# Pre-norm attention plus mixture of experts on eight cores: load order, layer-norm places, one spare piece and the slot-position products

## The diff under test

Six edits. (1) The two bias columns `bq`, `bk` are loaded ahead of the 16 tiles of `x`; the gate's weights get a semaphore of their own, waited for before the output projection; VectorE waits for the biases at their first use and no longer before the first layer norm. (2) The second layer norm has eight places, four of them in a region that holds attention's data before. (3) The last piece of the first `W1` is loaded when every `xn` store has landed and every transpose is done. (4) The slot positions take 16 products with a broadcast operand, where there were 136. (5) In the block loop the spare piece 0 for block b+2 is issued ahead of the wait for the scatter's landing and of the gather of `out` rows. (6) Within attention, `weighted_values` comes before one part of a projection, and the first block's token copy comes before the three copies to `SW`.

```diff
 def sync_prog(e):
     e.dma_start(b2f[:], b2_d).then_inc(S.b2_in, 16)
+    e.dma_start(bq_sb[:], bq_d).then_inc(S.consts, 16)
+    e.dma_start(bk_sb[:], bk_d).then_inc(S.consts, 16)
     for ts in range(4):
         e.dma_start(XI[ts][:], x_d[ts * 128:(ts + 1) * 128]).then_inc(x_in[ts // 2], 16)
...
-    e.dma_start(bq_sb[:], bq_d).then_inc(S.consts, 16)
-    e.dma_start(bk_sb[:], bk_d).then_inc(S.consts, 16)
...
-                        LN4[:, (ts % 4) * 1024:(ts % 4 + 1) * 1024]).then_inc(xn_out[ts % 4], 16)
+                        ln8(ts)).then_inc(xn_out[ts % 8], 16)
 def pool_prog(e):
...
-                    gwT_d.rearrange("(c p) e -> p c e", p=128)).then_inc(S.castc, 16)
+                    gwT_d.rearrange("(c p) e -> p c e", p=128)).then_inc(S.gw_in, 16)
...
-        for i in range(1, NPC):
+        for i in range(1, NPC - 1):
             e.wait_ge(S.wo_mm, 5 * i)
             first_w1(i)
+        for k in range(8):
+            e.wait_ge(xn_out[k], 32)
+        e.wait_ge(S.xt_tr, NTS)
+        first_w1(NPC - 1)
...
-        for r in range(4):
-            e.wait_ge(xn_out[r], 4 * NTS)
...
                 load_w2(b, 3)
+                if after:
+                    e.wait_ge(sw_mv[0], b + 1)
+                    load_w1_ahead(b + 2, 0)
                 e.wait_ge(S.y_out, 16 * b)
...
             gather_rows(b)
             if after:
-                for i in range(NSW):
+                for i in range(1 if b else 0, NSW):
                     e.wait_ge(sw_mv[i], b + 1)
                     load_w1_ahead(b + 2, i)
 def pe_prog(e):
-        e.wait_ge(S.castc, 32)
+        e.wait_ge(S.castc, 16)
...
+            if g >= LAG:
+                weighted_values(g - LAG)
             if n is not None and s % 4 == 2:
                 project(n, 6, NDC)
-            if g >= LAG:
-                weighted_values(g - LAG)
...
         e.wait_ge(S.wot_in, 16)
+        e.wait_ge(S.gw_in, 16)
...
         for ts in range(NTS):
-            for to in range(ts + 1, NTS + 1):
-                m = e.matmul(POS[:, to * 8:(to + 1) * 8], ones1[:], SELB[:, ts * 8:(ts + 1) * 8],
-                             start=False, stop=(ts == NTS - 1), skip_group_check=True)
+            later = NTS - ts
+            m = e.matmul(POS[:, (ts + 1) * 8:(NTS + 1) * 8].rearrange("p (t e) -> p t e", e=E), ones1[:],
+                         SELB[:, ts * 8:(ts + 1) * 8].unsqueeze(1).broadcast_to([128, later, E]),
+                         start=False, stop=(ts == NTS - 1), skip_group_check=True)
 def dve_prog(e):
         def chunk_evict(n):
...
+            if n == 0:
+                e.wait_ge(S.consts, 32)
...
         def v_evict(v):
+            if v == 0:
+                e.wait_ge(S.pool_ones, 4)
+                e.wait_ge(S.bv_in, 16)
...
-        e.wait_ge(S.consts, 32)
-        e.wait_ge(S.pool_ones, 4)
-        e.wait_ge(S.bv_in, 16)
...
+        copy_tokens(0)
         e.wait_ge(S.w1s, 16 * NPC)
...
-        copy_tokens(0)
 def act_prog(e):
...
-                if t >= 4:
-                    e.wait_ge(S.xt_tr, t - 3)
-                    e.wait_ge(xn_out[t % 4], 16 * (t // 4))
-                e.activation(LN4[:, (t % 4) * 1024:(t % 4 + 1) * 1024], X[t][:], AF.Identity,
+                if t >= 8:
+                    e.wait_ge(S.xt_tr, t - 7)
+                    e.wait_ge(xn_out[t % 8], 16 * (t // 8))
+                if t == 4:
+                    e.wait_ge(S.ctx_ev, 2 * 4 * NPAIR)
+                e.activation(ln8(t), X[t][:], AF.Identity,
```

More of the change, by code:

```diff
@@ L88 @@
     "xr2_in0", "xr2_in1", "xr2_in2",
-    "consts", "castc", "eps", "pool_ones",
+    "consts", "castc", "gw_in", "eps", "pool_ones",
     "ln_stats", "ln_aggr", "ln_sqrt", "ln_recip", "ln_rstd", "ln_apply", "ln_trans", "ln_copy",
@@ L96 @@
     "bo_in", "bo_add", "wot_in", "wo_mm", "x_upd", "l2_stats", "l2_aggr", "l2_sqrt", "l2_recip", "l2_rstd",
-    "l2_apply", "xn_out0", "xn_out1", "xn_out2", "xn_out3", "x_out0", "x_out1", "x_out2", "x_out3", "xt_tr", "xt_cp", "g_mm", "iotas", "e24_in", "b1_in", "b2_in",
+    "l2_apply", "xn_out0", "xn_out1", "xn_out2", "xn_out3", "xn_out4", "xn_out5", "xn_out6", "xn_out7", "x_out0", "x_out1", "x_out2", "x_out3", "xt_tr", "xt_cp", "g_mm", "iotas", "e24_in", "b1_in", "b2_in",
     "b2_prep", "b2t_in", "rte", "rte_exp", "rte_pos", "vals", "tab_op", "tab_mm", "tab_set", "tab_w", "xg_zero",
@@ L196, in build_program @@
     X = [x_at(f"X{ts}", (176 + 4 * ts) * KB if ts < 4 else 4 * (ts - 4) * KB + (512 if ts >= XPRE else 0)) for ts in range(NTS)]
-    LN4 = at("LN4", [128, 4 * 1024], BF16, 48 * KB + 512)
+    LN8 = (at("LN8a", [128, 4 * 1024], BF16, 48 * KB + 512), at("LN8b", [128, 4 * 1024], BF16, 112 * KB))
     XLN2 = at("XLN2", [128, 2 * 1024], BF16, 56 * KB + 512)
@@ L288, in build_program @@
     x_out = (S.x_out0, S.x_out1, S.x_out2, S.x_out3)
-    xn_out = (S.xn_out0, S.xn_out1, S.xn_out2, S.xn_out3)
+    xn_out = (S.xn_out0, S.xn_out1, S.xn_out2, S.xn_out3, S.xn_out4, S.xn_out5, S.xn_out6, S.xn_out7)
     xg_in = (S.xg_in0, S.xg_in1)
@@ L319, in pslot, with ln8 @@
         return (g % PSLOTS[h]) * 1024
+    def ln8(ts):
+        return LN8[ts // 4 % 2][:, ts % 4 * 1024:(ts % 4 + 1) * 1024]
     def p1_slot(n):
@@ L790, in pe_prog @@
                 for c in range(NDC):
-                    o = (ts % 4) * 1024 + c * 128
-                    t = e.transpose(psT2[ts % 2][:, c * 128:(c + 1) * 128], LN4[:, o:o + 128], identb[:])
+                    t = e.transpose(psT2[ts % 2][:, c * 128:(c + 1) * 128], ln8(ts)[:, c * 128:(c + 1) * 128], identb[:])
                 t.then_inc(S.xt_tr, 1)
```

## What the kernel has to compute

```python
x = x + attn(layernorm(x), Wq, bq, Wk, bk, Wv, bv, Wo, bo, rel_bias)   # 16 heads of 64, relative bias clipped at 128
x = x + moe(layernorm(x), gate_w, w1, b1, w2, b2)
# moe: probs = softmax(x @ gate_w.T); top 2 of 8 experts per token;
#      y = sum_k p_k * (relu(x @ w1[e_k] + b1[e_k]) @ w2[e_k] + b2[e_k])
# x: (8, 2048, 1024) float32; w1: (8, 1024, 4096); w2: (8, 4096, 1024)
```

## The kernel as it stood

| what | us |
|---|---|
| median of 3 runs (lowest, highest) | 2269.88 (2264.59, 2285.4) |
| the profiled execution, its time | 2271.24 |
| its span, slowest of 8 cores (fastest core) | 2269.7 (2174.5) |
| TensorE busy in it | 1866.7 (82%) |
| the first block's first matmuls (L845) start at | 925.63 |
| `WV`, 2048 KB, from issue to landing | 33.8 |
| `gw_sb`, 16 KB, from issue to landing | 47.5 |
| DMA share in 780 to 820, 820 to 846, 846 to 870, 870 to 911, 911 to 925 | 0.94, 1.03, 1.05, 0.98, 1.04 |
| the same in 940 to 955 | 0.03 |
| the chain's pieces `DMA W<-w,widx` at 1031.92 and `DMA W<-w2b,widb` at 1090.61 | 34.46 and 34.58 |

### One profiled run, no edit

The page is one execution under the profiler, slowest core; times in us unless marked ns, Lnnn a source line. Parts: engine busy times, 40 slices in busy tenths (PEclk is TensorE's granted clock), DMA queues, the critical chain, the costliest instruction groups (busy, mean ns, idle before and its releaser), DMA issues.

```text
span 2269.7 us, 45348 instructions; the slowest of 8 cores (2174.5 to 2269.7 us)
## 1 busy us (share of the span) xinstructions
PE 1866.7 (82%) x16422; PEld 1117.9 (49%) x16559; DVE 950.9 (42%) x1489; ACT 983.1 (43%) x1877; POOL 666.6 (29%) x605
## 2 busy tenths in 40 slices
PE   0978888888887773798798897878977987978998
PEld 0433222232222332576476576565765755756765
DVE  1766676667766655432233233132332322323331
ACT  0549988889989432222132133121322312322322
POOL 1000121212113620543233342323422422324441
PEclk9999999999999995799999998989988998989999
DMA  8255688777768399517817748377385286682100
GB/s 221 76 57 73 93 112 108 112 121 112 115 118 172 109 217 202 116 44 136 212 32 150 214 90 207 105 151 228 75 172 153 58 149 188 128 217 64 30 5 1
DMA packets 100749, 280.51 MB, mean 124 GB/s; under 512 B 49295, under 2 KB 49423, under 8 KB 93240
## 3 DMA queue, kind: packets, MB, share of 16 engines
q0 software_dynamic: 80928, 234.58, 52.5%
q1 hardware_dynamic: 19608, 43.02, 6.6%
HBM read 1241.06 MB, written 77.25 MB: 581 GB/s over the span
## 4 chain that ended last, share of the span: by engine, by line
PE 45%; DMA 28%; issue 13%; DVE 7%; ACT 5%; SPq 2%; POOL 1%; DVEq 0%; ACTq 0%; POOLq 0%
PE p_ps L845 15%; PE p_ps L867 14%; DMA W<-w,widx 12%; DMA W<-w2b,widb 8%; PE PV L751 5%; ACT PH L1338 4%; PE VA L694 3%; PE PJ L663 2%; PE SR L730 2%; DVE PH L1041 2%; DMA rd<-RCP 2%; DMA DEN<-U 2%; DVE U L1062 1%; DMA xn<-LN 1%; DMA bk_sb<-bk_c 1%
## 5 line engine op out<-in xcount | busy, mean ns | idle before, releaser
L1375 ACT ACTIVATE HID<-p_ps,b1x 128x128 bf16<-128x128 f32 x1248 | 354.4, 369 | 1022.8 <-PE p_ps L845 875.2
L845 PE MATMUL p_ps<-XT,W 128*128 128x128 bf16 x9984 | 608.9, 225 | 100.1 <-DMA W<-w,widx 71.7
L845 PEld LDWEIGHTS p_ps<-XT,W 128*128 128x128 bf16 x9984 | 593.2, 101 | 117.3 <-issue 108.1
L867 PE MATMUL p_ps<-W,HID 128*128 128x512 bf16 x2418 | 548.4, 384 | 56.1 <-DMA W<-w,widx 35.2
L1338 ACT ACTIVATE PH<-SR,BIAS 128x1024 bf16<-128x1024 f32 x512 | 531.5, 1116 | 77.0 <-PE SR L730 45.9
L867 PEld LDWEIGHTS p_ps<-W,HID 128*128 128x128 bf16 x2496 | 242.5, 99 | 362.0 <-issue 87.2
L1245 DVE COPY W<-SW 128x8192 bf16<-128x8192 bf16 x114 | 264.3, 2321 | 254.8 <-PE p_ps L845 172.9
L1288 DVE SCALAR_TENSOR_TENSOR XR<-p_ps,TAB,XR 128x512 f32<-128x512 f32 x78 | 55.0, 746 | 702.6 <-PE p_ps L867 486.4
L751 PE MATMUL PV<-PH,VT 128*65 128x512 bf16 x1024 | 270.3, 388 | 61.6 <-DVE U L1062 60.0
L481 POOL TENSOR_TENSOR CTX<-U,RB 64x512 bf16<-64x512 f32 x64 | 88.7, 1386 | 459.0 <-DMA RB<-rd 457.1
L751 PEld LDWEIGHTS PV<-PH,VT 128*65 128x65 bf16 x1024 | 103.3, 112 | 208.8 <-issue 133.3
(11 more groups left out here) (181 smaller groups left out, 1115.7 us busy)
## 6 DMA issues: line engine op xcount, KB each, us to landing
w2b<-w POOLq DMA_DIRECT2D x42, 1024.0 KB, 15.7
W<-w POOLq DMA_DIRECT2D x8, 2048.0 KB, 24.9
XI<-x SPq DMA_DIRECT2D x16, 512.0 KB, 26.4
RB<-rd SPq DMA_DIRECT2D x64, 128.0 KB, 7.1
out<-X SPq DMA_DIRECT2D x16, 512.0 KB, 20.8
ET<-rexp SPq DMA_DIRECT2D x16, 448.0 KB, 7.0
X<-x POOLq DMA_DIRECT2D x11, 512.0 KB, 21.9
xn<-LN SPq DMA_DIRECT2D x16, 256.0 KB, 19.8
```

The costliest lines, as they stand in the source:

```text
L845: m = e.matmul(p1_slot(n), W1[:, o:o + 128], XT[:, xo + dc * BLK:xo + (dc + 1) * BLK], start=(dc == 0), stop=(dc == NDC - 1))
L867: m = e.matmul(p2_ps[half][:], HID[:, fc * BLK:(fc + 1) * BLK], W2[:, o:o + 512], start=False, stop=(fc == 31))
L1375: e.activation(HID[:, fc * BLK:(fc + 1) * BLK], p1_slot(n), AF.Relu, bias=b1x[:, (b % 2) * 32 + fc:(b % 2) * 32 + fc + 1], scale=1.0).then ...
```

## Expected

The prediction took three places with different limits: `WV`'s landing at the start, DMA loads in the middle, the queue at expert changes. 2269.9 - 21 - 4 - 7 = 2238 us, range 2214 to 2258.

## On the chip

Faster: a run takes 2.7% less time than it did.

The changed kernel takes 2211.54 us (median of 4 runs, 2209.45 to 2223.58); the kernel before takes 2277.64 us beside it (4 runs). The ratio is 0.9726, 95% interval 0.9671 to 0.9782: 2.7% faster, about 62 us. In some executions of either kernel one die runs at a lower granted clock and the time is some per cent longer; all ratios leave those executions out. The profiled execution took 2210.79 us, with a span of 2209.2 us on its slowest core, core 6 again.

A forecast was written before the change was run, and what follows sets the result against it.

The forecast's parts named there:

- the case that output projection and routing keep their 30 us: The middle of the kernel keeps all the removed waits and products, over 30 us, giving a time near 2212 us.
- The start, forecast 21 us: Before the first `WV` products: small loads first let layer norm run while `x` arrives; `WV` lands near 38; minus 21 us.
- Output projection and routing, forecast 4 us of over 30: Between attention and experts: busy DMA still ends near 937 us, TensorE waits later for `W1` or `W2`; minus 4 us.
- The gap feared from loading the last `W1` piece later: In output projection and routing: the last `W1` piece, now behind the stores, may add a gap; no size given.
- Expert blocks, forecast 7 us: Block loop: spare piece 0 issued about 2.9 us earlier, up to 20 us kept over seven expert changes; minus 7 us taken.
- The way to the other side: At each of seven expert changes the row gather lands late by 8 us, costing 56 us, giving about 2294 us.

## Review

### Why the sign was right and the gain twice as large as forecast

The forecast was 2238 us, 1.4% faster, with 2214 as its low end. Measured were 2211.54 us, 2.5 us below that end, ratio 0.9726, 2.7% faster. The main cause is the start: the first product with `WV` comes 26 us earlier (59.6 to 33.9 us), and nearly all of it is kept. Of the 62 us, about 26 are the start, about 8 to 14 attention, and about 20 the expert blocks on the die that sets the time; the output projection and routing, where most of the edits lie, give nothing. The prediction also named about 2212 us, for the case that output projection and routing keep their 30 us. That this number was met is luck, as they kept none of it.

**The start, forecast 21 us.** The step was that only a bias load queued behind all of `x` kept layer norm waiting, and that `WV` is the next limit. It held. With this edit alone the first product with `WV` moved from 59.6 to 32.8 us and the kernel took 2239.34 us, 0.9881 of before. The size was off: the forecast put the landing of `WV` near 38 us, but it is issued at 2.3 us, and its old 33.8 us from there give 36.1; it landed at 34.4. In the sync queue the 4 KB bias column took 21.0 us to land behind `x` and 3.8 us ahead of it. The page "DMA: Bandwidth & Descriptors" of the Trainium skill, section "Issuing engines are not separate DMA queues", says that transfers started by different engines end on the same 16 DMA engines and interleave. The trace agrees in that `WV`, 2 MB and started by GpSimd, took 32.1 us to land while SyncE loaded `x`, and `WOT`, of the same size and also started by GpSimd, took 18.4 us at the end of attention.

**Output projection and routing, forecast 4 us of over 30.** That little would stay came out. The 26.24 us at an `xn` store and the 8.4 us of slot products went, and the first token gather grew from 12.25 to 28.04 us. From the last exponential to the first expert product the cores took 164.2 us before and 167.4 after, and 165.5 against 165.1 without and with these edits on otherwise equal kernels. The wait did not come where the forecast put it, at `W1` or `W2` in TensorE's first block, but one step earlier: the gather of the first tokens landed behind these loads, and TensorE stood idle 32.9 us for it. The reason given, that the weight loads end when they end, was tested: with the first `W2` read as bf16, half the bytes and another expert's weights, that gather took 10.16 us and the kernel 2179.01 us, 0.9611 of before. The gap feared from loading the last `W1` piece later was small: the DMA share was 0.77 in the 8 us before it was issued, and 0.96 to 1.04 around them.

**Attention, no term at all.** This step was missing: the sum had no term for the edit that issues the products into `PV` ahead of two projection matmuls. Put in on top of the start's edit, it cut TensorE's wait for the copy out of `PV` from 52.2 to 34.1 us, and attention from 590.5 to 582.4 us. The page of before showed 60 us of that wait. Another 7 us, from 597.4 to 590.5, came with the start's edit alone and are not explained.

**Expert blocks, forecast 7 us.** The step that failed is the mechanism: that a real load, queued 2.9 us sooner at each expert change, would shorten the wait for it. The first block behind a change lost 10.7 to 11.4 us without the piece ahead and 10.9 to 11.6 with it, so no earlier load shows. What fell was mainly the third block, on the slower die alone, from about 6.5 to about 3.3 us over its 29.2. In that block no load is left to wait for (DMA share 0.13). GpSimd, held some 24 us by a scatter that lands behind the loads, sends its backlog in one burst. In one such block of 35.7 us TensorE was idle for 3.4 us, in gaps that no semaphore ended, and had a granted clock of 0.90, where undisturbed blocks have 1.00. Seven changes times 3.2 us are 22, which is also the difference in time between the kernels with and without the piece ahead on one chip (0.9717 and 0.9816, with intervals that overlap). An earlier comparison on another chip, without the edits to output projection and routing, showed shorter blocks in the profile, 1294.4 against 1334.8 us, but no gain in time (0.9884 with the piece ahead, 0.9815 without). The faster die gains nothing, and does not set the time. Its cores have the same hold and the same burst without gaps, so the burst alone is not the cause; what makes the gaps, and why on one die only, is not shown.

**The way to the other side**, that the row gather lands too late at each change, for 56 us, is real, but not with one piece. With three pieces ahead VectorE stood idle 36.5 us for it, where it was 15.4 with one, the faster die's blocks grew from 1271 to 1334 us, 9 us per change, and the kernel took 2218.08 us.

Against the forecast, the start brought 5 us more than its 21, attention 8 to 14 in place of 0, and the blocks 20 in place of 7, by another mechanism than the one forecast.

### What to carry to other kernels

A small load that gates the first instruction belongs ahead of the bulk loads, and a wait belongs at the first use: here moved lines gave 26 us. Where the DMA share is near 1 over a whole stage, taking out waits and matmuls there only moves the idle time; count the bytes that must land before the next stage, and halve those. In a queue that one engine feeds in program order, one more transfer ahead of a wait can help and three can cost more than they bring (here 0.9726 and 0.979, with 63 us more in the faster die's blocks), so try each count; and look at the stage times of every core, since one die may lose time in a way that the other doesn't show.

### What the runs showed of the hardware

- With one program on eight cores, the four cores of one die took 1326 us for the expert blocks and the others 1267. On another chip the slower die was the other one (cores 0 to 3, 1331 against 1280, in the kernel without the piece ahead).
- On the slower die TensorE had 20 to 39 us of gaps in the first products that no semaphore released, in the kernels without the piece ahead, and 5 to 47 with it; on the other die at most 9, and mostly none. In the two blocks whose timelines were read they begin 34 and 29 matmuls into a block that follows a stall. The instruction loads of both dies looked alike (a mean of 1.04 to 1.13 us a packet on the eight cores before), so the trace shows no slower instruction loads on the slower die.
- On both dies GpSimd waited twice at each expert change, 12 to 30 us each time, for a scatter of `out` rows to land, in the kernel before; with no loads ahead of it the same scatter landed in 3.4 to 4.6 us (core 0 of the kernel before).
